# Cross-attention with a routed expert layer: the loads and operands ahead of the first batch spread over two issuing queues, constants and expert weights in another order

**Trace summary.** One profiled execution on the slowest core, in us unless ns is written; L12 is line 12 of the kernel. 1 busy time (PEld: TensorE's weight loads), 2 busy tenths in 40 slices (PEclk: granted clock), 3 DMA queues, 4 the chain that ended last, 5 costly groups with the idle time before them and its releaser, 6 DMA issues.

```text
span 972.5 us, 38836 instructions
## 1 busy us (share of the span) xinstructions
PE 858.0 (88%) x14337; PEld 565.5 (58%) x14338; DVE 514.2 (53%) x1669; ACT 609.6 (63%) x642; POOL 293.0 (30%) x522
## 2 busy tenths in 40 slices
PE   4498999999999999999999999999999999736893
PEld 2255666566656666666656665666666666426783
DVE  6044555565665565555655555555565555142231
ACT  0465766766767776776677667767767677703451
POOL 3022333333223223223323332223233332022654
PEclk7699999999999999999999999999999999956997
DMA  5557666665655555556666666655556665706761
GB/s 131 129 126 208 139 137 137 136 131 136 131 130 130 130 131 131 127 131 139 137 137 137 137 139 139 134 129 132 128 130 132 137 138 118 183 11 172 194 194 34
DMA packets 145326, 130.78 MB, mean 134 GB/s; under 512 B 66754, under 2 KB 131341, under 8 KB 145164
## 3 DMA queue, kind: packets, MB, share of 16 engines
q1 hardware_dynamic: 140428, 122.08, 55.3%
q0 software_dynamic: 3136, 5.08, 1.9%
q10 hardware_dynamic: 1728, 3.18, 1.1%
HBM read 41.24 MB, written 8.68 MB: 51 GB/s over the span
## 4 chain that ended last, share of the span: by engine, by line
PE 66%; DVE 14%; issue 8%; SPq 4%; DMA 4%; POOL 2%; DVEq 1%; ACT 1%; ACTq 0%; POOLq 0%
PE ps L1123 20%; PE ps L1084 12%; PE ps L1040 11%; PE ps L1021 10%; DVE arena L652 3%; DVE arena L657 3%; PE ps L1283 3%; PE ps L1269 3%; PE ps L1047 2%; DMA x_s<-in_x 1%; SPq L435 1%; SPq L430 1%; PE ps L1032 1%; PE ps L1054 1%; PE ps L1065 1%
## 5 line engine op out<-in xcount | busy, mean ns | idle before, releaser
L534 ACT ACTIVATE arena<-ps 128x1200 f32<-128x1200 f32 x512 | 571.4, 1169 | 241.7 <-PE ps L1084 241.6
L1123 PE MATMUL ps<-arena 128*17 128x200 f32 x6144 | 314.8, 338 | 0.0
L1123 PEld LDWEIGHTS ps<-arena 128*17 128x17 f32 x6144 | 155.1, 97 | 129.5 <-issue 63.7
L1084 PE MATMUL ps<-arena 64*128 64x100 bf16 x6144 | 196.1, 206 | 13.9 <-DMA lower_s<-in_lower 9.8
L1084 PEld LDWEIGHTS ps<-arena 64*128 64x128 bf16 x6144 | 156.5, 94 | 63.8 <-issue 32.3
L300 POOL TENSOR_TENSOR arena<-arena 128x512 bf16<-128x512 f32 (+1 forms) x96 | 106.4, 1108 | 226.6 <-DVE arena L660 226.6
L1021 PE MATMUL ps<-arena,wk_s 128*128 128x512 f32 (+1 forms) x192 | 106.4, 639 | 18.5 <-DVE run L760 7.7
L652 DVE CAST arena<-ps 128x512 bf16<-128x512 f32 (+1 forms) x96 | 63.3, 659 | 111.2 <-PE ps L1021 87.5
L1040 PE MATMUL ps<-wv_s,arena 128*128 128x128 f32 (+1 forms) x768 | 116.2, 291 | 0.1
L669 DVE COPY arena<-ps 128x512 f32<-128x512 f32 (+1 forms) x96 | 62.1, 647 | 102.0 <-PE ps L1040 102.0
L1040 PEld LDWEIGHTS ps<-wv_s,arena 128*128 128x128 f32 (+1 forms) x768 | 92.0, 187 | 19.4 <-issue 10.3
(11 more groups left out here) (111 smaller groups left out, 615.2 us busy)
## 6 DMA issues: line engine op xcount, KB each, us to landing
arena<-arena SPq DMA_DIRECT2D x192, 192.0 KB, 4.2
arena<-arena SPq DMA_DIRECT2D x192, 169.0 KB
arena<-in_ctxT SPq DMA_DIRECT2D x64, 256.0 KB, 3.2
arena<-arena SPq DMA_DIRECT2D x384, 25.0 KB, 1.9
arena<-in_ctxT SPq DMA_DIRECT2D x32, 210.0 KB, 2.7
arena<-in_pack SPq DMA_DIRECT2D x20, 259.0 KB, 3.1
arena<-y_dram SPq DMA_DIRECT2D x32, 128.5 KB, 2.7
arena<-in_pack ACTq DMA_DIRECT2D x12, 259.0 KB, 3.8
```

Of the source, the lines that this page charges most:

```text
L534: nc.scalar.activation(probs[u % PSLOTS], ps[:, r:r + UB, 0:4 * N], ACT.Exp, scale=SCALE)\
L1084: return nc.tensor.matmul(ps[:, bank, c * N:(c + 1) * N], ks[t // HT][rows, j, t % HT * P:(t % HT + 1) * P], qs[t // HT][rows, j, :], star ...
L1123: last = nc.tensor.matmul(ps[q:q + VW, O_BANK, c:c + 2 * N], va[:, t, p, :], probs[u % PSLOTS][:, k, i * 2 * N:(i + 1) * 2 * N], start=(t ...
```

**Timings so far.**

| | before |
|---|---|
| median of 3 runs | 979.33 us (977.67 to 981.0) |
| profiled execution | 974.46 us, span 972.5 us |
| TensorE matmul busy | 858.0 us (88%) |
| ScalarE busy | 609.6 us (63%) |
| VectorE busy | 514.2 us (53%) |
| GpSimd busy | 293.0 us (30%) |
| granted TensorE clock, mean | 0.955 |
| HBM read, written | 41.24 MB, 8.68 MB |

**Task.**

```python
def cross_attention(x1, x2, wq, wk, wv, wo, bo):
    q = (x1 @ wq.T).reshape(b, n, 16, 8).transpose(0, 2, 1, 3)
    k = (x2 @ wk.T).reshape(b, m, 16, 8).transpose(0, 2, 1, 3)
    v = (x2 @ wv.T).reshape(b, m, 16, 8).transpose(0, 2, 1, 3)
    attn = softmax(einsum('bhnd,bhmd->bhnm', q, k) * SCALE)
    out = einsum('bhnm,bhmd->bhnd', attn, v).transpose(0, 2, 1, 3).reshape(b, n, 128)
    return out @ wo.T + bo

def experts(rows):                       # top-1 routing, one expert for each row
    e = argmax(rows @ centroids.T)
    xn = layernorm(rows) * ln_g[e] + ln_b[e]
    return rows + relu(xn @ W1[e] + b1[e]) @ W2[e] + b2[e]

x = x + cross_attention(layernorm(x), ctx)
x = x + experts(layernorm(x))
```

**Modification.**

- ScalarE's queue issues the loads of x for three batches (two before), of the identity, of the query and value weights and of the bias, and four of the six query terms of the first copy; it also runs one small exponential at once.
- SyncE's queue issues the first half of batch 0's keys term by term, as each part is there; the second half follows the context of batch 1. The output weights, centroids, ranks and the rest of x follow, the other constants come after batch 0's issues, and the expert weights `w2` and `b2` after the stores of the padding rows at the end of the attention.
- The clearing of the two query copies moves from VectorE to GpSimd.
- VectorE and TensorE take the first batch's query ahead of the third chunk of keys. VectorE waits for the rest of x after batch 0, TensorE waits for the output weights, centroids and `lower` after batch 0, and GpSimd works batch 0 ahead of the two stores that wait for `ids` and `pad`.

```diff
 KINDS = {
-    "before": ["K0", "K1", "K2", "T", "Q", "V0", "V1", "Ta", "Qa"],
+    "before": ["K0", "K1", "T", "Q", "K2", "V0", "V1", "Ta", "Qa"],
...
-        consts = [("wk", wk_s[:, :], wkT), ("x0", x_s[:, 0:2, :], x[0:2].rearrange("b n d -> n b d")),
-                  ("bo", bo_s[:, :], bo), ("ident", ident_s[:, :], ident), ("wq", wq_s[:, :], wqT), ("wv", wv_s[:, :], wvT),
-                  ("pad", pad_s[:, :], pad_row), ("wo", wo_s[:, :], woT),
-                  ("cent", cent_s[:, :], centT), ("rank", rank_s[:, :], rank), ("lower", lower_s[:, :, :], lower),
-                  ("ids", ids_s[:, :], ids), ("run", run[:, :], first_row), ("first", first_s[:, :], first_row),
-                  ("headmask", headmask_s[:, :], headmask), ("prefix", prefix_s[:, :, :], prefix),
-                  ("tile_row", tile_row_s[:, :], tile_row),
-                  ("x1", x_s[:, 2:B, :], x[2:B].rearrange("b n d -> n b d")), ("w2", w2_s[:, :, :], w2),
-                  ("b2", b2_s[:, :, :], b2)]
+        consts = [("wk", wk_s[:, :], wkT),
+                  ("x0", x_s[:, 0:3, :], x[0:3].rearrange("b n d -> n b d")), ("ident", ident_s[:, :], ident),
+                  ("wq", wq_s[:, :], wqT), ("wv", wv_s[:, :], wvT), ("bo", bo_s[:, :], bo),
+                  ("wo", wo_s[:, :], woT), ("cent", cent_s[:, :], centT), ("lower", lower_s[:, :, :], lower),
+                  ("rank", rank_s[:, :], rank), ("run", run[:, :], first_row),
+                  ("x1", x_s[:, 3:B, :], x[3:B].rearrange("b n d -> n b d")),
+                  ("pad", pad_s[:, :], pad_row), ("ids", ids_s[:, :], ids),
+                  ("first", first_s[:, :], first_row), ("headmask", headmask_s[:, :], headmask),
+                  ("prefix", prefix_s[:, :, :], prefix), ("tile_row", tile_row_s[:, :], tile_row),
+                  ("w2", w2_s[:, :, :], w2), ("b2", b2_s[:, :, :], b2)]
+        QUERY_LOADS = (1, 6)
+        ROW_LOADS = (6, 12)
+        LATE_LOADS = (12, 18)
+        EXPERT_LOADS = (18, 20)
...
@@ -287,11 +293,13 @@
             pool.wait_ge(zeroed, 1)
             nc.gpsimd.memset(va[0:LAST, KT - 1, :, VW - 1:VW], 1.0).then_inc(pads_done, 1)
             nc.gpsimd.memset(ks[1].rearrange("r j m -> r (j m)").bitcast(F32), 0.0).then_inc(pads_done, 1)
-            pool.wait_ge(consts_ready, 4)
+            nc.gpsimd.memset(qs[0].rearrange("r j m -> r (j m)").bitcast(F32), 0.0).then_inc(pads_done, 1)
+            nc.gpsimd.memset(qs[1].rearrange("r j m -> r (j m)").bitcast(F32), 0.0).then_inc(pads_done, 1)
+            pool.wait_ge(consts_ready, 2)
             def met():
-                pool.wait_ge(consts_ready, 4)
...
@@ -362,18 +370,17 @@
                 if rows_before is not None:
                     store_rows(b - 1, b - 1, other)
-            last_part(0, 0, 0)
             query_norm(0)
-            last_part(0, 0, 1)
-            last_part(0, 0, 2)
+            for j in range(KC):
+                last_part(0, 0, j)
             query_norm(1)
+            batch(0, 1, None, True)
             for name in ("ids", "pad"):
                 pool.wait_ge(loaded[name], 16)
             for k in range(2):
                 nc.gpsimd.dma_start(y_dram[E * REGION + k * P // 2:E * REGION + (k + 1) * P // 2, :],
                                     pad_s[k * P // 2:(k + 1) * P // 2, :]).then_inc(row_stored[k], 16)
-            batch(0, 1, None, True)
...
             load(0, 1)
             for c in range(KC):
                 context(0, c)
-            load(1, 6)
-            sp.wait_ge(pads_done, 4)
-            sp.wait_ge(consts_ready, 4)
-            key_operand(0, 0, 0)
+            sp.wait_ge(pads_done, 6)
+            m0, mn = HALVES[0]
+            for r, (part, _) in enumerate(TERMS):
+                if part == 2:
+                    sp.wait_ge(k_split, 2)
+                else:
+                    sp.wait_ge(k_steps, 3 + part)
+                sp.dma_start(ks[0][r:P:DR, :, 0:mn], kparts[0][:, part, m0:m0 + mn]).then_inc(ks_loaded[0], 16)
             sp.wait_ge(q_split, 1)
-            query_operand(0, 0, 0)
-            key_operand(0, 0, 1)
-            query_operand(0, 0, 1)
-            load(6, len(consts) - 3)
+            for r in range(ACT_TERMS, len(TERMS)):
+                sp.dma_start(qs[0][r:P:DR, :, :], qparts[0][:, TERMS[r][1], :]).then_inc(qs_loaded[0], 16)
             for c in range(2):
                 sp.wait_ge(aux_ps, job(0, f"V{c}", "before") + 1)
                 context(1, c)
-            load(len(consts) - 3, len(consts) - 2)
+            key_operand(0, 0, 1)
+            query_operand(0, 0, 1)
+            load(*ROW_LOADS)
             batch(0, 1, "first")
-            load(len(consts) - 2, len(consts))
+            load(*LATE_LOADS)
             with sp.Fori(0, B // 2 - 2) as i:
...
             store_pads(1)
+            load(*EXPERT_LOADS)
             sp.wait_ge(flag_ready, 1)
...
+            for name, dst, src in consts[QUERY_LOADS[0]:QUERY_LOADS[1]]:
+                act.dma_start(dst, src).then_inc(loaded[name], 16)
+            act.wait_ge(consts_ready, 2)
+            nc.scalar.activation(warm[:, :], eps_s[:, :], ACT.Exp).then_inc(warmed, 1)
+            act.wait_ge(pads_done, 6)
+            act.wait_ge(q_split, 1)
+            for r in range(ACT_TERMS):
+                act.dma_start(qs[0][r:P:DR, :, :], qparts[0][:, TERMS[r][1], :]).then_inc(qs_loaded[0], 16)
             exponentials(0)
             with act.Fori(1, B) as b:
...
         @block.vector
         def _(dve):
+            nc.vector.memset(half_s[:, :], -0.5).then_inc(consts_ready, 1)
+            nc.vector.memset(eps_s[:, :], EPS).then_inc(consts_ready, 1)
             nc.vector.memset(s_all[:, :], 0.0).then_inc(s_cleared, 1)
             nc.vector.memset(s_inv_all[:, :], 0.0).then_inc(s_cleared, 1)
-            nc.vector.memset(half_s[:, :], -0.5).then_inc(consts_ready, 1)
-            nc.vector.memset(eps_s[:, :], EPS).then_inc(consts_ready, 1)
-            nc.vector.memset(qs[0], 0.0).then_inc(consts_ready, 1)
-            nc.vector.memset(qs[1], 0.0).then_inc(consts_ready, 1)
+
+            nc.vector.memset(ps[:, O_BANK - 1:O_BANK + 1, :], 0.0).then_inc(o_copied, 1)
             nc.vector.memset(ks[0].rearrange("r j m -> r (j m)").bitcast(F32), 0.0).then_inc(pads_done, 1)
-
-            nc.vector.memset(ps[:, O_BANK - 1:O_BANK + 1, :], 0.0).then_inc(o_copied, 1)
             for k, (s, n) in enumerate([(pv_done, PSLOTS), (sc_ps[0], 2 * UNITS), (g_v_ps, 1), (f_y_ps, 2),
                                         (g_pause, 1), (sc_ps[1], 2 * UNITS), (s_checked, 2)]):
                 nc.vector.memset(credit[0:1, k:k + 1], 0.0).then_inc(s, n)
-            for name in ("x0", "bo"):
-                dve.wait_ge(loaded[name], 16)
+            dve.wait_ge(loaded["x0"], 16)
...
-            def split_keys(kb, par, j, n, bank=AUX_BANK):
+            def high_keys(kb, par, j, n, bank):
                 m0, mn = KCH[j]
-                kp = ps[:, bank, 0:mn]
-                parts = kparts[par]
                 dve.wait_ge(aux_ps, n + 1)
                 if j == 0 and (not isinstance(kb, int) or kb >= 2):
                     for h in range(2):
                         dve.wait_ge(ks_loaded[h], kb * (len(TERMS) * 16) - len(TERMS) * 16)
-                nc.vector.tensor_copy(parts[:, 0, m0:m0 + mn], kp).then_inc(k_steps, 1)
+                nc.vector.tensor_copy(kparts[par][:, 0, m0:m0 + mn], ps[:, bank, 0:mn]).then_inc(k_steps, 1)
+
+            def rest_keys(kb, par, j, bank):
+
+                m0, mn = KCH[j]
                 dve.wait_ge(k_steps, kb * 2 * KC + 2 * j + 1)
                 if not isinstance(kb, int) or kb:
                     dve.wait_ge(k_split, kb * KC - (KC - 1 - j))
-                nc.vector.tensor_tensor(krest[j][:, 0:mn], kp, parts[:, 0, m0:m0 + mn], ALU.subtract)\
+                nc.vector.tensor_tensor(krest[j][:, 0:mn], ps[:, bank, 0:mn], kparts[par][:, 0, m0:m0 + mn], ALU.subtract)\
                     .then_inc(aux_free, 1)
+
+            def middle_keys(par, j, n):
+
+                m0, mn = KCH[j]
                 dve.wait_ge(aux_free, n + 1)
-                nc.vector.tensor_copy(parts[:, 1, m0:m0 + mn], krest[j][:, 0:mn]).then_inc(k_steps, 1)
+                nc.vector.tensor_copy(kparts[par][:, 1, m0:m0 + mn], krest[j][:, 0:mn]).then_inc(k_steps, 1)
+
+            def split_keys(kb, par, j, n, bank=AUX_BANK):
+                high_keys(kb, par, j, n, bank)
+                rest_keys(kb, par, j, bank)
+                middle_keys(par, j, n)
...
+            def early(name):
+                return job(0, name, "before"), EARLY_BANK[name]
+
+            (n0, bank0), (n1, bank1) = early("K0"), early("K1")
             link = query_stats(0, 0)
-            for j in range(KC):
-                split_keys(0, 0, j, job(0, f"K{j}", "before"), EARLY_BANK[f"K{j}"])
-                if j == 0:
-                    query_variance()
+            query_variance()
+            high_keys(0, 0, 0, n0, bank0)
             query_norm(0, 0)
```

(49 more changed lines are left out.)

**Effect.** Run time went down by 1.7%.

| | before | changed |
|---|---|---|
| median | 980.16 us (977.67 to 981.15, 4 runs) | 962.0 us (958.8 to 962.83, 4 runs) |
| ratio | | 0.9827, 95% interval 0.9805 to 0.9849 |
| span of the profiled execution | 972.5 us | 956.9 us |

The profiled executions took 974.46 and 958.8 us. Their spans differ by 15.6 us, less than the 18.2 us between the medians; the traces can account for the 15.6 us alone. When the two kernels were timed beside each other once more, the medians differed by 15.5 us (977.61 and 962.07 us).

The account below looks back on a forecast made before the run. The prediction took waiting, not work, as the bound: TensorE for `lower`, then VectorE for the rest of x. It summed 11 + 5 = 16 us off 979.3 to 963 us, in a range of 957 to 970.

Parts of the forecast that it names:

- 11 us from an earlier start: First exponential of batch 0: predicted at 22.5 to 23 us instead of 33.87, counted as 11 us saved.
- 5 us from batches 0 and 1: First exponential of batch 0 to that of batch 2: 10 us over two steady batches, 5 kept as gain.
- nothing lost at the end: End of the kernel: expert weights queue behind padding stores landed at 850.88, first wanted after 881.97 us, priced at nothing.
- the wait for the constant `lower`: Start of batch 0: TensorE, all prepared, stands 9.81 us until `lower` lands; first scores at 31.98 us.
- the prologue's own end: Start of batch 0: without the wait, scores follow the prologue, ready at 22.2 us and perhaps another microsecond shorter.
- x would hold the third context of batch 1: Batch 1: context and operands issued behind x's 13.89 us load on the same queue may hold TensorE some 4 us.
- strongest other way: x holds batch 1's operands, no excess returns, expert weights delay the end over 13 us: 982 us; chance of slower 0.03.

**Why the prediction was right.**

The forecast was 963 us, made of 11 us from an earlier start and 5 us from batches 0 and 1, with nothing lost at the end. The time is 962.0 us against 980.16, ratio 0.9827. The main cause of the gain is that batch 0 starts 12.4 us earlier (first exponential at 21.45 us against 33.87) and no longer stops for the rest of x (batch 1's keys are split at 26.62 us against 47.00). The forecast had that mechanism. That its sum came out so closely is in part luck: it missed two losses, and other parts came out better than it said.

- **Where the start was bound.** The forecast read the wait for the constant `lower` as the bound and said that the prologue's own end, near 22 us, would take its place. That held: the first scores moved from 31.98 to 20.59 us. The exponential follows 0.9 us later instead of 1.9, as its table is loaded at 3.17 us and no longer at 32.58 (1.28 us).
- **What that wait is worth.** The forecast added it to the rest as a term of its own, 11 us. That was wrong as a price: with TensorE's wait moved alone the kernel took 976.69 us against 976.19 (ratio 1.0007, 0.9991 to 1.0024). Two later events stood in line behind it, the context of batch 1 (TensorE idle 6.89 us for it) and the rest of x (VectorE idle 24.82 us until 48.45 us). The 11 us count only once those come earlier too. The changed kernel moves all of them, so the sum survived.
- **Waits against order of issue.** With the waits of TensorE, VectorE and GpSimd moved and the order of issue left, the kernel took 967.48 us, ratio 0.9900 (0.9871 to 0.9928): by the medians about half of the gain, by the start of batch 2 in the traces (90.91 us, against 94.32 and 78.82) less. There TensorE's first key projection of batch 1 still stood until 35.52 us for a context issued behind the constants; in the changed kernel it starts at 24.51. How the rest divides between this order, the earlier table load and the other edits, no run separates. With every issue of ScalarE's given back to SyncE and all else of the change kept, the kernel took 962.33 us (ratio 0.9860, 0.9830 to 0.9891), the first exponential came 1.0 us later and the rest of x was issued 3.3 us later; the effect on the time could not be told from the scatter. The Trainium skill, in "DMA: Bandwidth & Descriptors", section "Issuing engines are not separate DMA queues", says that issuing from several engines saves only the issue time. This case agrees as far as its numbers go: no delay larger than those 3.3 us shows.
- **Batches 0 and 1.** From the first exponential of batch 0 to that of batch 2 the kernel before needed 60.45 us, 10 us more than two steady batches. The forecast kept 5 of these as gain, and expected that x would hold the third context of batch 1 for about 4 us. The traces give 60.45 - (78.82 - 21.45) = 3.1 us, and the reason was another: that context was hardly held in the changed kernel, while the move of `ids` and `pad` behind SyncE's operand issues made GpSimd stand 13.17 us and ScalarE 7.02 us in batch 1. The forecast did not look at who else reads the late constants. With `ids` and `pad` loaded ahead of the rest of x, batch 1 took a steady 25.1 us and the kernel 955.33 us (ratio 0.9782, 0.9755 to 0.9809). The stretch was then 72.89 - 21.54 = 51.35 us, so 9 of the 10 us came back and not 5.
- **The end.** The expert weights were priced at nothing, since TensorE first wants them long after the padding stores. The step that failed is that only their reader was asked. They are issued right behind the padding stores, for which GpSimd waits before it scatters the last rows, and both move over the same 16 DMA engines, which were busy throughout from 830 to 840 us (share 1.06, against 0.26 with the weights loaded early). With the weights loaded behind batch 0 as before, and all else changed, the kernel took 956.44 us against 962.07 us beside it, 5.6 us less. Traces of that pair put 2.5 us into the later landing of the padding stores, 1.0 us into the rest of the way to the expert layer and 0.3 us into that layer. Another 0.9 us lie ahead of batch 2, where TensorE's granted clock from 10 to 20 us was 1.00 instead of 0.77, for no reason that the runs show, and 1.0 us of the 5.6 stands in no trace. So the late load costs about 3.4 us by the traces and at most 5.6 by the times. The forecast's strongest other way named this delay, at over 13 us. That the load slows the stores is read from one pair of kernels with the load moved; it was not tried at other places near the end, and whether the shared queue or the shared engines matter is open.
- **Why the sum came out.** At batch 2 the start gave 12.4 us, 1.4 more than forecast, and batches 0 and 1 gave 3.1, 1.9 less: 15.5 us, against 16 forecast and 15.6 at the end of the span. The 3.1 are themselves what was left of some 9 us after the wait for `ids`, which the forecast did not have, took 6. At the end the late expert weights do not appear as a loss between the two traces: the stretch from the last attention line to the expert layer takes 39.2 us before and 39.6 changed, since the padding stores landed slowly in the profiled kernel before too (7.54 us, against 5.38 us with only TensorE's wait moved).

What stays open: whether early `ids` and early expert weights add up. With `ids` early batch 1 has no wait left to hide the weights' load in, and with the old order of issue a context behind that load kept TensorE idle for 5.93 us in batch 1.

**What to carry to other kernels.**

Waits at a start stand in line behind each other: before pricing one, look for the next event that arrives no earlier, for a wait moved alone can be worth nothing (here 9.81 us of idle, and a ratio of 1.0007). When constants are loaded later, list every engine that reads them, not only the one that the move was meant for: here GpSimd, which reads `ids` early in its program, held VectorE and TensorE behind it. A load "wanted late" need not be free: ask what is wanted early and moves beside it.

**What the runs showed of the hardware.**

- A load of 2560 KB (the expert weights) was issued right behind 3084 KB of padding stores on the same queue. The last store then landed 7.42 to 8.97 us after it was issued in four traces (8.97 and 8.00 us in the changed kernel's), against 5.38 to 7.54 us in four with the load elsewhere; 8.00 and 5.60 us are the pair that differs in nothing else.
- After TensorE had stood idle from 58 to 63 us in batch 1 of the changed kernel, its granted clock was 0.50 of full speed (1.2 of 2.4 GHz) until 67 us and 1.00 again from 68 us; 24 score matmuls took 1.18 us at the lower level and 0.73 us at the higher.
